# Contracting the feed-forward's last term over all 128 rows

## The chip, the cores and the metric

The kernel runs on the eight cores of one Trainium2 chip. Each core computes half of one of the four sequences, with no traffic between cores. The metric is the device time, in microseconds, of the slowest core. Below, TensorE is called PE (its weight loads PEld), VectorE DVE, ScalarE ACT, GpSimd POOL, and the queue that starts transfers SP.

## What is computed

A Macaron block: half a step of a local-attention network with two layers (called ffn1 here), global attention (attn), and half a step of the same local network again (ffn2). Each layer of the local network ends with a gated feed-forward of 682 hidden units:

```python
DIM = 256
HID = int(DIM * 4 * 2 / 3)          # 682
...
h = (h - mu) / jnp.sqrt(var + 1e-05) * lg + lb
h = h @ w1 + b1
a, g = jnp.split(h, 2, axis=-1)
h = a * jax.nn.gelu(g, approximate=False)
x = x + h @ w2 + b2
```

The second product, `h @ w2 + b2`, contracts 682 hidden units. 682 is 5 x 128 + 42. The bias enters as one more unit whose activation is 1, so the last of the six terms has 42 + 1 = 43 rows.

## The kernel before

Tokens lie in tiles of 128. A core holds eight tiles; ffn1 works on all eight in both layers (16 tiles), ffn2 brings five of them to the end in both layers (10 tiles). Two neighbouring tiles make a group; a group that starts at an odd tile has one. That makes 8 groups in ffn1 and 6 in ffn2, with 26 tiles in all.

Every float32 product is made from three matmuls per term: each operand is split into a high part and a remainder, and `product` (lines 721 to 723) issues high x high, high x low and low x high for one term, then goes on to the next, all into one accumulator bank. One operand is loaded into the array first (a row of PEld in the trace), the other streams past it (the MATMUL row). In the trace a MATMUL row ends with its input: `43*128 43x256` means 43 rows by 128 columns loaded, and 43 rows by 256 columns streamed.

The work of a tile is cut into stages, and a table of numbers in `SCHEDULES` gives each stage a time. All engines walk through the same sorted list of stages, each issuing its own part of a stage in this order. The stages of the feed-forward are FA and FB (first product, in chunks of 128 hidden units, GELU on ACT, the gate on DVE at line 1190, the high part on ACT at line 1038, the low part on POOL at line 1295) and F2 (second product, `feed_forward_out`). F2 is for each tile of the group one product of 6 terms, 18 matmuls. Its activations `actT_hi` and `actT_lo` are 128 x 6 x 256, its weights `w2_hi` and `w2_lo` are 128 x 6 x 256. Of chunk 5 (`HF`), only rows 0 to 41 are activations, and row 42 is the constant 1 for the bias; the product reads 43 rows of it.

Between F2 and the stages around it PE changes to other work: transposes (lines 729 and 847), rough scores whose maxima DVE takes (line 750, released by DVE line 1142), scores and values of the attention (lines 772 to 789). Where other engines aren't ready, PE waits in its queue.

The constant row is written once in ffn1 and once in ffn2, in a stage called TAIL, by DVE: it sets 32 rows (32 to 63) of chunk 5 to 1 in the high part and to 0 in the low part. The chunks later overwrite rows 0 to 41. The weights of the last term come in as their own piece ("2", HF, KH): two transfers into rows 0 to 42 of a staging slot, then a copy of 43 x 256 on ACT (line 949) and a subtraction of the same shape on DVE (line 1091).

`Constants` are made at the start on POOL: among them the identity `ident`. Its last step is a copy at line 223, after which the semaphore `done` is raised; PE's first stage waits for it.

Of the kernel before, what the change touches and what calls it, by code (L numbers as in the profile page):

```python
# [15 lines left out]
F32 = mybir.dt.float32  # L16
# [7 lines left out]
P = 128  # L24
# [224 lines left out]
def local_block(nc, phase, c, signals, chains, x_tile, x_rest, w, rope, layers, schedule, x_0=None, result=None,  # L249
                prelude=None, after=None):  # L250
# [11 lines left out]
    _, NT, D = x_tile.shape  # L262
# [7 lines left out]
    HF = HID // P  # L270
    HT = HID - HF * P
    KH = HF + 1
    FT = 2
    FN = FT * P
# [98 lines left out]
    with ExitStack() as ctx:  # L373
# [66 lines left out]
        actT_hi, actT_lo = (sb(f"actT_{p}", [P, KH, FN], F32R) for p in ("hi", "lo"))  # L440
        w1_hi, w1_lo = (sb(f"w1_{p}", [P, KD, 2 * HID], F32R) for p in ("hi", "lo"))
        w2_hi, w2_lo = (sb(f"w2_{p}", [P, KH, D], F32R) for p in ("hi", "lo"))
# [6 lines left out]
        def weights_in(piece):  # L449

            _, kind, i, k = pieces[piece]
            room_of = staged[:, piece % SLOTS, :]
            if kind == "qkv":
                cols = slice(i * SLOT, (i + 1) * SLOT)
                return room_of, wqkv_hi[:, k, cols], wqkv_lo[:, k, cols]
            if kind == "o":
                rows = slice(i * 2, i * 2 + 2)
                return room_of[:, 0:2 * D].rearrange("p (c n) -> p c n", c=2), wo_hi[:, rows, :], wo_lo[:, rows, :]
            if kind == "1":
                cols = slice(i * HID, (i + 1) * HID)  # L460
                return room_of[:, 0:HID], w1_hi[:, k, cols], w1_lo[:, k, cols]
            if i == HF:
                tail = slice(0, HT + 1)
                return room_of[tail, 0:D], w2_hi[tail, HF, :], w2_lo[tail, HF, :]
            return (room_of[:, 0:(k - i) * D].rearrange("p (c n) -> p c n", c=k - i), w2_hi[:, i:k, :], w2_lo[:, i:k, :])

        work_ps = [pb(f"work_ps{n}", [P, 512]) for n in range(4)]
# [45 lines left out]
        def run():  # L513
# [102 lines left out]
            def wait_for_rest(engine, seen):  # L616

                if after and not seen:
                    seen.append(True)
                    engine.wait_ge(*after.ended)  # L620


            def sync(sp):
# [23 lines left out]
                def load_piece(n):  # L647
                    layer, kind, i, k = pieces[n]
                    room_of, arrived = weights_in(n)[0], piece_in[n % SLOTS]
                    if kind == "qkv":  # L650
                        load(arrived, room_of, of("wqkv", layer)[k * P:(k + 1) * P, i * SLOT:(i + 1) * SLOT])
                    elif kind == "o":
                        load(arrived, room_of, of("wo", layer)[i * 2 * P:(i + 1) * 2 * P, :]
                             .rearrange("(c p) n -> p c n", p=P))
                    elif kind == "1":
                        load(arrived, room_of, of("w1", layer)[k * P:(k + 1) * P, i * HID:(i + 1) * HID])
                    elif i == HF:

                        load(arrived, room_of[0:HT, :], of("w2", layer)[HF * P:HID, :])
                        load(arrived, room_of[HT:HT + 1, :], of("b2", layer))  # L660
                    else:
                        load(arrived, room_of, of("w2", layer)[i * P:k * P, :].rearrange("(c p) n -> p c n", p=P))
# [54 lines left out]
            def tensor(eng):  # L717
                def product(out, parts):

                    for k, (ahi, alo, bhi, blo) in enumerate(parts):  # L720
                        eng.matmul(out, ahi, bhi, start=(k == 0), stop=False)  # L721
                        eng.matmul(out, ahi, blo, start=False, stop=False)  # L722
                        last = eng.matmul(out, alo, bhi, start=False, stop=(k == len(parts) - 1))  # L723
                    return last
# [80 lines left out]
                def feed_forward_out(f):  # L805
                    for t in range(len(groups[f])):
                        bank, cols = work.fill(eng, ("z", f, t)), slice(t * P, (t + 1) * P)
                        if t == 0:
                            eng.wait_ge(act_lo.semaphore, act_lo.value((f, KH - 1)))
                        parts = []  # L810
                        for m in range(KH):
                            n = P if m < HF else HT + 1
                            parts.append((actT_hi[0:n, m, cols], actT_lo[0:n, m, cols], w2_hi[0:n, m, :],
                                          w2_lo[0:n, m, :]))
                        product(bank[:, 0:D], parts).then_inc(work_ready, 1)

                for stage, n, *part in plan:
# [83 lines left out]
                    if stage == "F2":  # L901
                        eng.wait_ge(piece_split, splits + pieces_until(layer_of(groups[n][0]), "2"))
                        feed_forward_out(n)
# [22 lines left out]
            def scalar(eng):  # L926
# [10 lines left out]
                for stage, n, *part in plan:  # L937
                    if stage == "WS":
                        layer, kind, _, _ = pieces[n]
                        source, hi, _ = weights_in(n)  # L940
                        eng.wait_ge(piece_in[n % SLOTS], piece_count(n))
                        if kind != "qkv":
                            wait_for_rest(eng, rest)
                        if layer > 0:

                            done, f = first_of(layer) - 1, last_group[layer - 1]
                            work.wait_filled(eng, {"qkv": ("qkv", done, 1), "o": ("y", done), "1": ("a", f, KH - 1),
                                                   "2": ("z", f, len(groups[f]) - 1)}[kind])
                        eng.activation(hi, source, ACT.Copy).then_inc(piece_hi, 1)
# [98 lines left out]
            def vector(eng):  # L1048
# [26 lines left out]
                for stage, n, *part in plan:  # L1075
# [12 lines left out]
                    if stage == "WS":  # L1088
                        source, hi, lo = weights_in(n)
                        eng.wait_ge(piece_hi, base(piece_hi) + n + 1)  # L1090
                        eng.tensor_tensor(lo, source, hi.bitcast(F32), ALU.subtract).then_inc(piece_split, 1)  # L1091
                    if stage == "TAIL":

                        wait_for_rest(eng, rest)
                        tail = slice(HT // 32 * 32, (HT // 32 + 1) * 32)
                        eng.memset(actT_hi[tail, HF, :].bitcast(F32), 1.0)
                        eng.memset(actT_lo[tail, HF, :].bitcast(F32), 0.0)
                    if stage == "H":
                        low((stage, n))
                    if stage == "A1":  # L1100
# [215 lines left out]
            for n in range(N_TILES):  # L1316
                t = slot(n)
                if last_layer(n):
# [3 lines left out]

            end = N_TILES - 1
            part = Part(timed, sync, tensor, scalar, vector, gpsimd)
            part.banks_left = {"work": [work.last(n) for n in range(4)], "s": [sc.last(0)],
                               "st": [st.last(n) for n in range(2)], "o": [ov.last(0)]}
# [24 lines left out]
            -0.044, 0.991, 2.065, 2.972, 3.975, 4.975, 5.975, 6.975, 8.159, 9.153, 10.181, 11.181, 12.187,  # L1351
            13.187, 14.184, 15.182],
        "once": [
            ("TAIL", -1.566), ("SET", 0.778)],
        "extra": [
],
        "moved": [
# [960 lines left out]
```

## Time and profile before

| | us |
|---|---|
| median of 3 runs | 1106.1 (1105.7 to 1107.6) |
| the profiled run | 1114.6 |
| span of its slowest core (2), first to last instruction | 1112.8 |
| spans of the eight cores | 1095.2 to 1112.8 |
| mean granted TensorE clock, core 2 / core 4 | 0.860 / 0.897 |
| busy on core 2: PE / PEld | 888.2 / 745.3 |
| busy on core 2: DVE / ACT / POOL | 654.8 / 545.3 / 444.4 |

The profile is one execution, 8.5 us longer than the median; 1.8 us of its time lie outside the span. A row of the timeline gives the start, the duration, engine, line, operation, and in brackets the idle time before it and who ended it. Matmuls overlap, so what one costs PE is not its duration but the distance from its start to the start of the next. The granted clock is 1.00 at full speed (2.4 GHz) and 0.50 at the lower level (1.2 GHz); stretches of 0.81 are seen too.

### The profile page before, as it was taken

To read this page: it belongs to the slowest core of one execution; us is meant where nothing else is said; L and a number is where in the kernel's file an instruction comes from. 1 tells how busy PE (TensorE), PEld (TensorE's weight loads), DVE (VectorE), ACT (ScalarE), POOL (GpSimd) and SP (SyncE) were. 2 spreads that over 40 slices of the span, in tenths; PEclk is the share of its full clock that TensorE was granted. 3 is DMA by queue.
4 is the path that set the end of the run, shared out by engine and by line. 5 is a ranking of instruction groups with operands and counts; after the bars stand their busy time and mean duration, and the time that the engine had idled before them with its cause. 6 is when DMAs were issued, how large, how long until landed. Compare 5 with 4: busy or idle time off the path is not lost. (4 is left out here: it accounts for less than half of the span.)

```text
span 1112.8 us, 16787 instructions; the slowest of 8 cores (1095.2 to 1112.8 us)
## 1 busy us (share of the span) xinstructions
PE 888.2 (80%) x5841; PEld 745.3 (67%) x5841; DVE 654.8 (59%) x1832; ACT 545.3 (49%) x986; POOL 444.4 (40%) x585
## 2 busy tenths in 40 slices
PE   1479987988988888667888897995588886788996
PEld 1368886978777888656555554554467785667996
DVE  4777746566767653677888774124776425666342
ACT  2454654556565654324365756652464533454442
POOL 4766643645546522534212000026743124754121
PEclk9768877899999999968689998996798977777787
DMA  7220001000020012001000014000111200100000
GB/s 157 64 54 8 8 8 54 8 8 8 12 63 14 3 39 61 5 1 48 1 1 1 2 33 86 1 1 1 30 47 39 52 11 12 48 20 4 5 11 20
DMA packets 46980, 29.18 MB, mean 26 GB/s; under 512 B 29854, under 2 KB 42288, under 8 KB 46896
## 3 DMA queue, kind: packets, MB, share of 16 engines
q1 hardware_dynamic: 46896, 28.10, 9.9%
q8 instruction: 48, 0.79, 0.3%
q14 instruction: 36, 0.29, 0.1%
HBM read 25.73 MB, written 0.66 MB: 24 GB/s over the span
## 5 line engine op out<-in xcount | busy, mean ns | idle before, releaser
L1295 POOL TENSOR_TENSOR ffn_actT_lo<-ffn_act,ffn_actT_hi 128x256 fp32r<-128x256 f32 (+1 forms) x84 | 57.8, 694 | 148.9 <-ACT ffn_actT_hi L1038 148.3
L721 PE MATMUL ffn_work_ps<-ffn_hnT_hi,ffn_w_hi 128*128 128x256 f32 (+1 forms) x336 | 101.3, 302 | 12.6 <-DVE ffn_kA L1052 5.3
L989 ACT ACTIVATE ffn_probs<-ffn_st_ps 128x512 f32<-128x512 f32 (+1 forms) x108 | 59.6, 558 | 101.6 <-PE ffn_st_ps L775 100.8
L2062 DVE CUSTOM_DVE_ANT_0 attn_s_ps<-attn_s_ps,attn_rough_mask 128x512 f32<-128x512 f32 (+3 forms) x160 | 91.3, 629 | 17.4 <-PE attn_s_ps L1717 17.3
L723 PE MATMUL ffn_work_ps<-ffn_hnT_hi,ffn_w_lo 128*128 128x256 f32 (+1 forms) x336 | 98.9, 295 | 0.0
L722 PE MATMUL ffn_work_ps<-ffn_hnT_lo,ffn_w_hi 128*128 128x256 f32 (+1 forms) x336 | 98.7, 294 | 0.0
L721 PE MATMUL ffn_work_ps<-ffn_wqkv_hi,ffn_hT_hi 128*128 128x512 f32 x160 | 77.5, 485 | 22.0 <-DVE ffn_hT_lo L1052 15.0
L1264 POOL TENSOR_TENSOR ffn_inv<-ffn_inv,minus_half 128x8 f32<-128x8 f32 x53 | 89.7, 1692 | 4.4
L1700 PE MATMUL attn_st_ps<-attn_qT,attn_kT 128*128 128x256 f32 x288 | 77.8, 354 | 12.7 <-ACT attn_qT L1942 7.3
L1190 DVE SCALAR_TENSOR_TENSOR ffn_act<-ffn_work_ps,ffn_b,ffn_act 128x256 f32<-128x256 f32 (+1 forms) x84 | 38.7, 463 | 76.7 <-PE ffn_work_ps L723 49.3
L789 PE MATMUL ffn_o_ps<-ffn_v,ffn_probs 128*128 128x65 f32 x416 | 83.3, 292 | 0.0
L774 PE MATMUL ffn_st_ps<-ffn_qA,ffn_kA 128*128 128x256 f32 (+1 forms) x216 | 83.2, 386 | 0.0
L750 PE MATMUL ffn_s_ps<-ffn_kA,ffn_qA 128*128 128x256 f32 (+1 forms) x208 | 51.0, 330 | 39.6 <-DVE ffn_top L1142 35.7
L1700 PEld LDWEIGHTS attn_st_ps<-attn_qT,attn_kT 128*128 128x128 f32 x288 | 53.7, 207 | 36.9 <-ACT attn_probs L1897 17.0
L1142 DVE CUSTOM_DVE_ANT_0 ffn_s_ps<-ffn_s_ps,band 128x256 f32<-128x256 f32 (+1 forms) x176 | 69.0, 433 | 15.4 <-PE ffn_s_ps L750 15.2
L1283 POOL CAST ffn_kB<-ffn_kA 64x512 fp32r<-64x512 f32 x54 | 32.8, 607 | 108.9 <-ACT ffn_kA L935 108.9
L721 PEld LDWEIGHTS ffn_work_ps<-ffn_hnT_hi,ffn_w_hi 128*128 128x128 f32 x336 | 65.1, 194 | 16.2 <-DVE ffn_kA L1052 6.2
L787 PE MATMUL ffn_o_ps<-ffn_v,ffn_probs 128*128 128x65 f32 x368 | 75.2, 289 | 0.0
L1897 ACT ACTIVATE attn_probs<-attn_st_ps 128x512 f32<-128x512 f32 x96 | 55.2, 596 | 35.9 <-PE attn_st_ps L1709 23.0
L722 PE MATMUL ffn_work_ps<-ffn_wqkv_lo,ffn_hT_hi 128*128 128x512 f32 x160 | 71.8, 449 | 0.0
L723 PE MATMUL ffn_work_ps<-ffn_wqkv_hi,ffn_hT_lo 128*128 128x512 f32 x160 | 70.7, 442 | 0.0
L772 PE MATMUL ffn_st_ps<-band_bf,ident_bf 128*128 128x256 bf16 (+1 forms) x192 | 57.7, 300 | 14.8 <-ACT ffn_qB L997 8.7
(210 smaller groups left out, 2731.0 us busy)
## 6 DMA issues: line engine op xcount, KB each, us to landing
ffn_staged<-in_L_ffn_wqkv SPq DMA_DIRECT2D x16, 384.0 KB, 5.7
ffn_staged<-in_L_ffn_w SPq DMA_DIRECT2D x16, 341.0 KB, 3.7
ffn_rot<-in_rope_local SPq DMA_DIRECT2D x27, 128.0 KB, 4.1
ffn_staged<-in_L_ffn_wo SPq DMA_DIRECT2D x8, 256.0 KB, 4.8
ffn_x_shift<-x_tile SPq DMA_DIRECT2D x26, 63.5 KB
ffn_staged<-in_L_ffn_w SPq DMA_DIRECT2D x4, 384.0 KB, 3.5
x_tile<-in_L_attn_x SPq DMA_DIRECT2D x8, 128.0 KB, 4.0
ffn_staged<-in_L_ffn_w SPq DMA_DIRECT2D x4, 256.0 KB, 4.7
```

Source lines behind the costliest of these rows:

```text
L721: eng.matmul(out, ahi, bhi, start=(k == 0), stop=False)
L722: eng.matmul(out, ahi, blo, start=False, stop=False)
L723: last = eng.matmul(out, alo, bhi, start=False, stop=(k == len(parts) - 1))
L774: eng.matmul(out3, kA[:, h, a, :], queries(qA, h), start=False, stop=False)
L787: eng.matmul(out[:, m, :], probs[:, (j - 1) % 2, h, P:2 * P], v1[:, of_v(j - 1), h, :], start=True, stop=False)
L789: last = eng.matmul(out[:, m, :], probs[:, j % 2, h, 0:P], v1[:, of_v(j), h, :], start=starts(j), stop=True)
L989: eng.activation(probs[:, n % 2, h:h2 + 1:h2 - h, mine], st.of(use)[:, :, mine], ACT.Exp).then_inc(st.freed(use), 1)
L1142: last = eng.tensor_tensor_reduce(rough, rough, band[:, keys], 1.0, MASKED, ALU.add, ALU.max, top[:, n % 2, h:h + 1])
L1264: chain.step(eng.tensor_tensor(inv[:, n % 2, mine], inv[:, n % 2, mine], c["minus_half"][:, mine], ALU.pow))
L1295: eng.tensor_tensor(actT_lo[0:rows, m, 0:width], act[0:rows, m % 2, 0:width], actT_hi[0:rows, m, 0:width].bitcast(F32), ALU.subtract)\
L1700: last = eng.matmul(bank[:, m * PT:(m + 1) * PT], kT[:, h // 2, j * P:(j + 1) * P], qT[:, h // 2, h % 2, n % 2, :], start=True, stop=not m ...
L2062: last = eng.tensor_tensor_reduce(keys, keys, mask, 1.0, MASKED, ALU.add, ALU.max, to)
```

## The change

The last term contracts all 128 rows. For that three things differ: the product passes all rows of each operand; the weights' last piece is split into high and low over all 128 rows (the transfers still bring 43; below them the slot holds numbers of an earlier piece); and TAIL writes chunk 5 whole: column 42 of the identity, repeated over 256 columns, so that row 42 is 1 and all others 0, and zeros over all rows of the low part. Since TAIL now reads the identity, it waits in ffn1 for the constants and stands later in the order.

```diff
             if i == HF:
-                tail = slice(0, HT + 1)
-                return room_of[tail, 0:D], w2_hi[tail, HF, :], w2_lo[tail, HF, :]
+
+                return room_of[:, 0:D], w2_hi[:, HF, :], w2_lo[:, HF, :]
...
                         for m in range(KH):
-                            n = P if m < HF else HT + 1
-                            parts.append((actT_hi[0:n, m, cols], actT_lo[0:n, m, cols], w2_hi[0:n, m, :],
-                                          w2_lo[0:n, m, :]))
+                            parts.append((actT_hi[:, m, cols], actT_lo[:, m, cols], w2_hi[:, m, :], w2_lo[:, m, :]))
...
                         wait_for_rest(eng, rest)
-                        tail = slice(HT // 32 * 32, (HT // 32 + 1) * 32)
-                        eng.memset(actT_hi[tail, HF, :].bitcast(F32), 1.0)
-                        eng.memset(actT_lo[tail, HF, :].bitcast(F32), 0.0)
+                        if prelude:
+                            prelude.wait(eng)
+                        eng.tensor_copy(actT_hi[:, HF, :], c["ident"][:, HT:HT + 1].to_broadcast([P, FN]))
+                        eng.memset(actT_lo[:, HF, :].bitcast(F32), 0.0)
...
         "once": [
-            ("TAIL", -1.566), ("SET", 0.778)],
+            ("TAIL", -1.000), ("SET", 0.778)],
```

On PE the order of instructions is the same. On DVE it moves at one place, the start of ffn1. DVE's first instructions before (the table of TAIL puts its two writes ahead of the first tile's statistics):

```order
1 L1073 MEMSET ffn_x_shift 1x128
2 L1074 MEMSET ffn_v_69 128x48
3 L1096 MEMSET ffn_actT_hi 32x256
4 L1097 MEMSET ffn_actT_lo 32x256
5 L1081 BN_STATS ffn_x_bn<-x_tile 128x6
6 L1083 BN_AGGR ffn_x_mv<-ffn_x_bn 128x2
7 L1086 TENSOR_SCALAR x_tile<-x_tile,ffn_x_mv,ffn_x_rstd 128x256
```

DVE's first instructions after the change:

```order
1 L1071 MEMSET ffn_x_shift 1x128
2 L1072 MEMSET ffn_v_69 128x48
3 L1079 BN_STATS ffn_x_bn<-x_tile 128x6
4 L1081 BN_AGGR ffn_x_mv<-ffn_x_bn 128x2
5 L1095 CAST ffn_actT_hi<-ident 128x256
6 L1096 MEMSET ffn_actT_lo 128x256
7 L1084 TENSOR_SCALAR x_tile<-x_tile,ffn_x_mv,ffn_x_rstd 128x256
```

The two writes now stand between the first tile's statistics and its normalisation, and have 128 rows in place of 32.

## Rows read from the trace of the kernel before

**Rows 1.** The page, part 1: busy us, share of span, instructions.

```profile
PE 888.2 (80%) x5841; PEld 745.3 (67%) x5841; DVE 654.8 (59%) x1832; ACT 545.3 (49%) x986; POOL 444.4 (40%) x585
```

**Rows 2.** Timeline of PE, an F2: start, duration (us), engine, line, operation.

```profile
228.40 0.28 PE L723 MATMUL ffn_work_ps<-ffn_w_hi,ffn_actT_lo 128*128 128x256 f32 x1
228.61 0.38 PE L721 MATMUL ffn_work_ps<-ffn_w_hi,ffn_actT_hi 43*128 43x256 f32 x1
228.84 0.28 PE L722 MATMUL ffn_work_ps<-ffn_w_lo,ffn_actT_hi 43*128 43x256 f32 x1
228.95 0.27 PE L723 MATMUL ffn_work_ps<-ffn_w_hi,ffn_actT_lo 43*128 43x256 f32 x1
229.16 0.38 PE L721 MATMUL ffn_work_ps<-ffn_w_hi,ffn_actT_hi 128*128 128x256 f32 x1
229.38 0.28 PE L722 MATMUL ffn_work_ps<-ffn_w_lo,ffn_actT_hi 128*128 128x256 f32 x1
229.50 0.28 PE L723 MATMUL ffn_work_ps<-ffn_w_hi,ffn_actT_lo 128*128 128x256 f32 x1
...
231.46 0.28 PE L723 MATMUL ffn_work_ps<-ffn_w_hi,ffn_actT_lo 43*128 43x256 f32 x1
231.67 0.28 PE L772 MATMUL ffn_st_ps<-band_bf,ident_bf 128*128 128x256 bf16 x1
```

**Rows 3.** Timeline of PE, first product's chunk 5: 42 columns loaded in place of 128.

```profile
1097.49 0.30 PE L723 MATMUL ffn_work_ps<-ffn_hnT_hi,ffn_w_lo 128*128 128x256 f32 x1
1097.62 0.30 PE L721 MATMUL ffn_work_ps<-ffn_hnT_hi,ffn_w_hi 128*42 128x256 f32 x1
```

**Rows 4.** Timeline of PE, the last group's F2, granted clock 0.50 there.

```profile
1104.19 0.41 PE L723 MATMUL ffn_work_ps<-ffn_w_hi,ffn_actT_lo 128*128 128x256 f32 x1
1104.54 0.58 PE L721 MATMUL ffn_work_ps<-ffn_w_hi,ffn_actT_hi 43*128 43x256 f32 x1
1104.92 0.41 PE L722 MATMUL ffn_work_ps<-ffn_w_lo,ffn_actT_hi 43*128 43x256 f32 x1
1105.13 0.32 PE L723 MATMUL ffn_work_ps<-ffn_w_hi,ffn_actT_lo 43*128 43x256 f32 x1
```

**Rows 5.** Groups by form, PE line 721 of F2: busy us, mean ns.

```profile
L721 PE MATMUL ffn_work_ps<-ffn_w_hi,ffn_actT_hi 128*128 128x256 f32 x130 | 39.7, 306 | 6.7 <-POOL ffn_actT_lo L1295 5.5 <-ACT ffn_v L964 1.3
...
L721 PE MATMUL ffn_work_ps<-ffn_w_hi,ffn_actT_hi 43*128 43x256 f32 x26 | 10.4, 399 | 0.0
```

**Rows 6.** Busy by windows, cores 2, 4, 2, 4: PE, PEld, DVE, ACT, POOL, clock.

```profile
0.00:231.12 231.12, 169.95 (x980) 148.32 (x980) 146.76 (x378) 111.15 (x190) 132.03 (x180) 0.81 0.18 44
0.00:226.50 226.50, 162.24 (x979) 139.35 (x980) 144.86 (x378) 111.04 (x190) 131.66 (x180) 0.88 0.18 44
924.30:1107.40 183.10, 151.28 (x941) 137.59 (x940) 88.55 (x243) 80.62 (x155) 75.21 (x95) 0.76 0.05 15
917.40:1089.90 172.50, 134.99 (x940) 122.05 (x939) 88.21 (x243) 80.33 (x155) 75.66 (x95) 0.89 0.05 16
```

**Rows 7.** PE's longest waits, 165 to 470 us: total us, times, longest.

```profile
PE ffn_work_ps L729 <- DVE ffn_top L1142: 11.7, 7, 6.8
```

**Rows 8.** Timeline of POOL and DVE at the program's start.

```profile
5.42 0.40 POOL L223 CAST band_edge_T<-ffn_act 128x256 bf16<-128x256 f32 x1 [1.90 <-DMA edge_keep<-in_edge_keep]
...
6.23 0.57 POOL L1224 TENSOR_TENSOR ffn_x_rstd<-ffn_x_rstd,minus_half 128x1 f32<-128x1 f32 x1
6.83 0.41 DVE L1086 TENSOR_SCALAR x_tile<-x_tile,ffn_x_mv,ffn_x_rstd 128x256 f32<-128x256 f32 x1 [3.36 <-POOL ffn_x_rstd L1224]
```

**Rows 9.** Timeline of DVE around TAIL in ffn2.

```profile
768.37 0.27 DVE L1097 MEMSET ffn_actT_lo<- 32x256 f32 x1
...
774.37 0.69 DVE L1052 TENSOR_TENSOR ffn_qB<-ffn_work_ps,ffn_qA 64x512 fp32r<-64x512 f32 x1 [5.72 <-ACT ffn_qA L935]
```

**Rows 10.** Groups by form, ACT's copy at 128 and 42 rows.

```profile
L1038 ACT ACTIVATE ffn_actT_hi<-ffn_act 128x256 fp32r<-128x256 f32 x60 | 24.6, 410 | 9.7 <-DVE ffn_act L1190 9.7
...
L1038 ACT ACTIVATE ffn_actT_hi<-ffn_act 42x256 fp32r<-42x256 f32 x12 | 5.0, 417 | 5.9 <-DVE ffn_act L1190 5.6
```

## The prediction

> **What bounds the kernel now.** I read the page's busy shares first. PE is busy 888.2 us, 80% of the span, DVE 59%, ACT and POOL less [rows 1]. No stage is PE alone: PE waits here and there for maxima from DVE (11.7 us in seven waits between 165 and 470 us, the largest item of its waits [rows 7]). So PE sets most of the pace, and a microsecond of PE is worth something under a microsecond of time.
>
> How much, the cores tell, because two of them ran the same stretch at different granted clocks. Up to the second F2 group's end, core 2 (clock 0.81) took 231.1 us with PE busy 170.0 us, core 4 (0.88) 226.5 with 162.2: 4.6 us of time for 7.7 of PE, 0.60. From 924 us to the last product core 2 (0.76) took 183.1 us with 151.3 busy, core 4 (0.89) 172.5 with 135.0: 10.6 for 16.3, 0.65 [rows 6]. DVE, ACT and POOL did the same work in both. I take 0.6 for the whole kernel. The attention between, where nothing changes, has no part in it.
>
> Then the timeline of PE in F2, start to start. Between two terms of 128 rows a matmul starts 0.12 us after the one before (229.38 to 229.50). Into the term of 43 rows it is 0.21 and then 0.23; within it 0.11; out of it 0.21 and then 0.22 [rows 2]. The three matmuls of 43 rows are as long as others once they run, but going to them and coming back costs time. At the lower clock the same step reads 0.35 and 0.38, against 0.21 within the term [rows 4]. The groups by form say that it holds for all 26: the first matmul of 43 rows lasts 399 ns in the mean, that of 128 rows 306 [rows 5]. A change in the count of columns does not do this: from 128 to 42 loaded columns the distance is 0.13 us, although the stretch isn't one of full clock [rows 3].
>
> The Trainium skill (TensorEngine Tiling (Array Packing), Key Properties) says that changing the tiling mode drains the engine. By that rule a term of 43 rows, which fits into half of the array's rows, would be a change of mode, and the rows above agree for rows of the array; for columns [rows 3] they don't, since 42 columns go in without a gap.
>
> **The change part by part.** *The product (removes two switches for each tile).* An entry costs (0.21 - 0.12) + (0.23 - 0.12) = 0.20 us, an exit into another product (0.21 - 0.12) + (0.22 - 0.12) = 0.19, an exit into other work 0.09 (231.46 to 231.67 is 0.21) [rows 2]. There are 26 entries, 14 exits into a product, 11 into other work, and after the last there is nothing. That makes 5.2 + 2.7 + 1.0 = 8.9 us. If an exit into other work hid a second step too, it would be 11 x 0.10 = 1.1 more, 10.0. Four exits lie ahead of a wait of PE and may be worth nothing (0.5 less). An entry at the lower clock costs (0.35 - 0.21) + (0.38 - 0.21) = 0.31 in place of 0.20 [rows 4]; about 8 of the 26 lie in slower stretches, mostly at 0.81, which adds some 0.3. I take 9.0 us of PE, between 8.4 and 10.3. What the added rows cost: nothing in the array's own pace, since within the term 43 rows start every 0.11 to 0.12 us as 128 rows do [rows 2].
>
> What of this is on the path: 9.0 x 0.6 = 5.4 us. The last group's F2 is wholly on it, since nothing else is left to do. It has two entries (0.31 and 0.20) and one exit (about 0.15), 0.66 us, of which 40% isn't in the 5.4 yet: 0.26 more. Together 5.7 us.
>
> *The weights' last piece.* ACT's copy of 256 columns lasts 410 ns at 128 rows and 417 at 42 [rows 10], so four pieces of 128 rows cost what they did. I take the same for DVE's subtraction, whose work goes by columns too; no row here has it at both heights, and even 0.3 us each, four times, is 1.2 us on an engine that is 59% busy. Nothing is queued differently.
>
> *TAIL in ffn1 (moved, and a wait added).* DVE now waits for the constants, which are done when the copy at 5.42 ends, at 5.82 us. Behind this wait stands the first tile's normalisation, and behind that PE's first transposes. But the normalisation waits in any case for POOL's root, which POOL issues after the constants and ends at 6.80 [rows 8]. Between 5.82 and 6.80 DVE has 0.98 us for the two writes. A write of 32 x 256 lasts 0.27 us [rows 9], a DVE pass that reads and writes 128 x 256 in that place 0.41 [rows 8], so the pair is 0.68 us and hides, with 0.3 us left. If the copy were twice as long, the start would slip by 0.1 us. SP issues nothing in this stage, POOL nothing, and the statistics of the first tile come earlier than they did, but their result is taken up by POOL only after the constants. Zero, between -0.1 and +0.3.
>
> *TAIL in ffn2.* Same place in the order, one write longer by 0.14 us. DVE is idle for 5.72 us soon after [rows 9]. Zero.
>
> *The sum* against the profiled run: span 1112.8 - 5.7 = 1107.1, and with the 1.8 us around it 1108.9. That run was 8.5 us longer than the median; stretches at 0.81 can account for it [rows 6]. Off the median: 1106.1 - 5.7 = **1100.4 us**. About 0.2%, or 2.2 us, is what a measurement of this kernel can tell from no change.
>
> **The rivals.** *Rows don't matter to PE.* The Trainium skill (TensorE: Matmul & The Clock Gate, LDWEIGHTS) says that a load of 32 rows takes the same time as one of 128, since columns set it. By that page alone nothing would change. As a mechanism of this kernel: the gap would belong to the last term's place, or to its operands in memory, and stay when it has 128 rows; time 1106.1. For it: within the term the distances are those of full rows [rows 2]. Against it: the exit costs as much as the entry, and by then all operands are old. Chance 0.07.
>
> *The freed PE time turns into waits.* F2 is dense, and the first thing that PE does after it is often held by DVE's maxima [rows 7] or by ACT. If only the last group and a quarter of the rest came through, it would be 0.66 + 8.3 x 0.25 = 2.7 us: 1103.4, and with less 1104.5. Against it: the 0.60 and 0.65, though a clock acts on all of PE's work and this change on F2 alone. Chance 0.13.
>
> *All of it comes through, and more.* With 10.3 us and a PE that is held less, and perhaps a product less at the lower clock (18 matmuls at 0.21 against 0.12 us [rows 2, 4], 1.6 us): 1106.1 - 10.3 = 1095.8 down to 1094.2. Chance 0.19.
>
> *Slower: the granted clock falls for longer.* PE works with fewer gaps, and 85 more rows carry numbers past it. In the profiled run core 2 had 0.76 from 924 us on where core 4 had 0.89, and took 10.6 us more for it [rows 6]. If such a stretch came to the slowest core in the timed runs too, the time would be 1100.4 + 10.6 = 1111. It decides from about half of that stretch on (5.7 us): less still leaves a gain. Against it: the three runs lie within 1.9 us of each other, 7 us below the profiled one, so they seldom have it; and 78 of some 5800 matmuls change. Chance 0.08, of which 0.06 ends slower and 0.02 about equal.
>
> **How the numbers follow.** The forecast (a gain of 3 to 8.5 us, 1097.6 to 1103.1) has what is left, 0.53. Faster by over 0.2%: 0.53, 0.19 and half of the second rival, 0.06, make 0.78. Within 0.2%: 0.07 + 0.07 + 0.02 = 0.16. Slower: 0.06. The range reaches from 1095.0 to 1106.5: it leaves out the clock rival (0.08) and the lowest end of the third (some 0.05).
>
> **What would show it.** In the changed kernel's timeline, every start in an F2 should be 0.12 us after the one before at full clock, through the last term and out of it; the first matmul of the last term should be as long as its neighbours (0.28 in place of 0.38). If it still shows 0.21 and 0.23, the first rival holds. Two F2 products should take 36 x 0.12 = 4.3 us in place of some 4.9. PE's busy time hardly tells, as the gaps aren't idle in it. The waits of PE for DVE's maxima should grow by what doesn't come through, some 3 us over all. The first transposes should still start at 7.3 us, and the last F2 should be 0.66 us shorter for the same clock. The prediction would be wrong if the cost of a switch were an effect of something else in the program's order, or if the distance between matmuls of 128 rows grew.

## The result, and the profile after

| | before | after |
|---|---|---|
| median of 13 runs each, us | 1106.9 | 1103.1 (1102.0 of the 11 undisturbed) |
| ratio to before, 95% interval | | 0.9952 (0.9935 to 0.9968) |
| a second set, same kernel (e7_after), us | 1107.4 | 1098.5, ratio 0.9926 (0.9911 to 0.9941) |
| mean span of the eight cores, us | 1101.0 to 1101.6 | 1093.5 and 1092.6 |
| mean granted clock over all cores | 0.894 | 0.897 and 0.898 |
| slowest core over the mean, us | 4.1 | 6.2 and 4.5 |

By these ratios the change makes the kernel faster by 5.3 us in one set of runs and 8.2 in the other. Ratios, means, and the medians in the table of experiments leave out runs in which one die was disturbed, with a lower granted clock and a longer time on its cores (3 of 27 runs of the kernels with 65 or more rows, 12 of 88 of the kernel before). The mean span, over all eight cores and all these runs of a kernel, is steadier than the time of the slowest core (its error is 0.2 to 0.6 us), and the experiments are read by it too. It fell by 7.5 and 8.6 us. For the first set the spans of the kernel before were not kept, so the 7.5 sets it against 1101.0 of a later set.

The head of the page of the changed kernel (span, then busy time by engine):

```profile
span 1100.2 us, 16787 instructions; the slowest of 8 cores (1087.2 to 1100.2 us)
## 1 busy us (share of the span) xinstructions
PE 864.3 (79%) x5841; PEld 725.2 (66%) x5841; DVE 655.2 (60%) x1832; ACT 545.7 (50%) x986; POOL 445.6 (41%) x585
```

The profiled run of before had longer stretches at 0.81, so its 888.2 us of PE [rows 1] can't be set against 864.3; its core 4, which had none, shows 864.3 too. That equality is a coincidence of two clocks, 0.897 there and 0.890 here. The gap at a switch does count as busy, since the matmul after it is recorded as longer (0.38 in place of 0.28 us), so closing the gaps must lower this sum. Over all eight cores it does: with the same TAIL and weights' piece, 43 rows (e1_rows43 below) had PE busy for 869.4 us in the mean at clock 0.892, the changed kernel for 858.6 at 0.896.

The timeline of PE in the same F2 as [rows 2], in the changed kernel (start, duration, engine, line, operation):

```profile
225.13 0.28 PE L723 MATMUL ffn_work_ps<-ffn_w_hi,ffn_actT_lo 128*128 128x256 f32 x1
225.24 0.28 PE L721 MATMUL ffn_work_ps<-ffn_w_hi,ffn_actT_hi 128*128 128x256 f32 x1
225.35 0.28 PE L722 MATMUL ffn_work_ps<-ffn_w_lo,ffn_actT_hi 128*128 128x256 f32 x1
225.47 0.28 PE L723 MATMUL ffn_work_ps<-ffn_w_hi,ffn_actT_lo 128*128 128x256 f32 x1
225.58 0.28 PE L721 MATMUL ffn_work_ps<-ffn_w_hi,ffn_actT_hi 128*128 128x256 f32 x1
225.69 0.28 PE L722 MATMUL ffn_work_ps<-ffn_w_lo,ffn_actT_hi 128*128 128x256 f32 x1
...
227.51 0.28 PE L723 MATMUL ffn_work_ps<-ffn_w_hi,ffn_actT_lo 128*128 128x256 f32 x1
227.62 0.28 PE L772 MATMUL ffn_st_ps<-band_bf,ident_bf 128*128 128x256 bf16 x1
```

The last term of the first tile is the second to fourth row. Into it, within it and out of it every start comes 0.11 to 0.12 us after the one before, where [rows 2] had 0.21, 0.23, 0.21 and 0.22; the way into other work is 0.11 in place of 0.21.

What happens at the switch shows in the weight loads. In the kernel before (core 2, timeline of PEld, around the first rows of [rows 2]):

```profile
228.29 0.19 PEld L723 LDWEIGHTS ffn_work_ps<-ffn_w_hi,ffn_actT_lo 128*128 128x128 f32 x1
228.61 0.18 PEld L721 LDWEIGHTS ffn_work_ps<-ffn_w_hi,ffn_actT_hi 43*128 43x128 f32 x1
228.72 0.19 PEld L722 LDWEIGHTS ffn_work_ps<-ffn_w_lo,ffn_actT_hi 43*128 43x128 f32 x1
...
229.15 0.19 PEld L721 LDWEIGHTS ffn_work_ps<-ffn_w_hi,ffn_actT_hi 128*128 128x128 f32 x1
```

Between matmuls of one height a load starts with the matmul before its own and so runs 0.11 to 0.12 us ahead (load 228.29, its matmul 228.40). The first load of another height starts only with its own matmul (228.61 and 228.61; 229.15 and 229.16). In the changed kernel the load of the last term starts at 225.13 and its matmul at 225.24. In the F2s at full clock, over all eight cores, the load leads its matmul by 0.11 to 0.12 us 2841 times and by nothing at all 260 switches; in e4_adjacent below it is the same. So at a switch the load isn't done ahead; why PE holds it back isn't shown.

The groups by form of the changed kernel have one row where [rows 5] had two:

```profile
L721 PE MATMUL ffn_work_ps<-ffn_w_hi,ffn_actT_hi 128*128 128x256 f32 x156 | 44.1, 283 | 7.7 <-POOL ffn_actT_lo L1294 6.2 <-ACT ffn_v L962 1.5
```

The last F2 of the program has 0.12 us throughout as well (1094.73, 1094.85, 1094.97 into its last term); this core was at full clock there, so that it is no measure of a saving against [rows 4].

The program's start, timeline of POOL and DVE, where [rows 8] stood:

```profile
5.33 0.40 POOL L223 CAST band_edge_T<-ffn_act 128x256 bf16<-128x256 f32 x1 [1.81 <-DMA edge_keep<-in_edge_keep]
5.77 0.29 DVE L1095 CAST ffn_actT_hi<-ident 128x256 fp32r<-128x256 f32 x1 [1.50 <-POOL band_edge_T L223]
...
6.06 0.27 DVE L1096 MEMSET ffn_actT_lo<- 128x256 f32 x1
6.23 0.57 POOL L1223 TENSOR_TENSOR ffn_x_rstd<-ffn_x_rstd,minus_half 128x1 f32<-128x1 f32 x1
6.84 0.41 DVE L1084 TENSOR_SCALAR x_tile<-x_tile,ffn_x_mv,ffn_x_rstd 128x256 f32<-128x256 f32 x1 [0.50 <-POOL ffn_x_rstd L1223]
```

TAIL's two writes lie between the constants and the end of POOL's root, take 0.56 us, and leave DVE 0.50 us idle. The normalisation starts at 6.84, as before at 6.83. A set of 128 rows lasts 0.27 us as one of 32 did.

PE's waits from 165 to 470 us in the changed kernel (total us, times, longest), against [rows 7]:

```profile
PE ffn_work_ps L729 <- DVE ffn_top L1141: 11.4, 7, 6.5
...
PE ffn_s_ps L750 <- DVE ffn_top L1141: 5.8, 7, 1.3
```

The first was 11.7, and the second 5.8, in the kernel before. In this stretch the time that PE was freed of has not turned into waits for DVE's maxima. Over the whole program a third of it has turned into waits. PE's idle time (span less busy time, mean of the eight cores of a profiled execution) is 233.1 to 233.5 us in the kernels with 43 and 64 rows (e1, e2 below) and 235.8 to 237.2 in those with 65, 96 and 128: 3.1 us more, known to some 0.5. Of these, 1.8 us stand right behind three F2 groups of ffn2, where PE then waits for DVE: 0.96, 2.5 and 1.8 us became 1.5, 3.2 and 2.4. One of them on core 4, in e1_rows43 and in the changed kernel:

```profile
972.17 0.55 PE L750 MATMUL ffn_s_ps<-ffn_kA,ffn_qA 128*128 128x256 f32 x1 [2.79 <-DVE ffn_top L1143]
971.86 0.55 PE L750 MATMUL ffn_s_ps<-ffn_kA,ffn_qA 128*128 128x256 f32 x1 [3.34 <-DVE ffn_top L1141]
```

### The profile page after: what moved, and what is told of

Its sections match the earlier page's. It is cut to its first block and busy times, and to the rows that moved or that the text cites. A ratio compares the mean times of both kernels' runs of the same rounds, so it can differ in the third digit from the quotient of the medians.

```text
span 1100.2 us, 16787 instructions; the slowest of 8 cores (1087.2 to 1100.2 us)
## 1 busy us (share of the span) xinstructions
PE 864.3 (79%) x5841; PEld 725.2 (66%) x5841; DVE 655.2 (60%) x1832; ACT 545.7 (50%) x986; POOL 445.6 (41%) x585
## 5 line engine op out<-in xcount | busy, mean ns | idle before, releaser
L721 PE MATMUL ffn_work_ps<-ffn_hnT_hi,ffn_w_hi 128*128 128x256 f32 (+1 forms) x336 | 98.8, 295 | 11.6 <-DVE ffn_kA L1050 5.7
L723 PE MATMUL ffn_work_ps<-ffn_hnT_hi,ffn_w_lo 128*128 128x256 f32 (+1 forms) x336 | 96.3, 288 | 0.0
L722 PE MATMUL ffn_work_ps<-ffn_hnT_lo,ffn_w_hi 128*128 128x256 f32 (+1 forms) x336 | 96.1, 287 | 0.0
L774 PE MATMUL ffn_st_ps<-ffn_qA,ffn_kA 128*128 128x256 f32 (+1 forms) x216 | 80.7, 375 | 0.0
L789 PE MATMUL ffn_o_ps<-ffn_v,ffn_probs 128*128 128x65 f32 x416 | 80.6, 284 | 0.0
L787 PE MATMUL ffn_o_ps<-ffn_v,ffn_probs 128*128 128x65 f32 x368 | 72.9, 281 | 0.0
L721 PEld LDWEIGHTS ffn_work_ps<-ffn_hnT_hi,ffn_w_hi 128*128 128x128 f32 x336 | 62.3, 185 | 15.7 <-DVE ffn_kA L1050 6.6
L750 PEld LDWEIGHTS ffn_s_ps<-ffn_kA,ffn_qA 128*128 128x128 f32 x208 | 34.7, 206 | 52.6 <-issue 36.4
```

The lines of the kernel that those rows point to most:

```text
L750: last = eng.matmul(out, qA[:, h, i % RQ, :], keys, start=True, stop=True)
L774: eng.matmul(out3, kA[:, h, a, :], queries(qA, h), start=False, stop=False)
L787: eng.matmul(out[:, m, :], probs[:, (j - 1) % 2, h, P:2 * P], v1[:, of_v(j - 1), h, :], start=True, stop=False)
L789: last = eng.matmul(out[:, m, :], probs[:, j % 2, h, 0:P], v1[:, of_v(j), h, :], start=starts(j), stop=True)
```

## The experiments

All kernels in one table; "PE" is the working of PE's time against the changed kernel, from the distances of the timeline, and "idle" PE's idle time in the profiled execution, mean of the eight cores (236.4 in the changed kernel and its likes).

| kernel | runs | median us | ratio to before (95%) | mean span | clock | PE, us | idle, us |
|---|---|---|---|---|---|---|---|
| e1_rows43 | 10 | 1106.9 | 1.0002 (0.9989 to 1.0016) | 1101.1 | 0.894 | +9.0 | 233.5 |
| e2_rows64 | 9 | 1106.0 | 0.9994 (0.9980 to 1.0009) | 1100.1 | 0.895 | +9.0 | 233.1 |
| e11_rows65 | 1 | 1101.0 | | 1093.3 | 0.895 | 0 | 236.0 |
| e3_rows96 | 6 | 1100.2 | 0.9936 (0.9903 to 0.9969) | 1093.1 | 0.898 | 0 | 237.2 |
| e4_adjacent | 12 | 1103.0 | 0.9965 (0.9953 to 0.9977) | 1097.3 | 0.897 | +5.5 | 235.1 |
| e9_dose1 | 9 | 1110.4 | 1.0033 (1.0022 to 1.0043) | 1103.5 | 0.895 | +10.1 | 234.2 |
| e5_dose | 4 | 1121.6 | 1.0128 (1.0115 to 1.0142) | 1114.1 | 0.889 | +20.3 | 230.9 |
| e6_noterm | 3 | 1096.4 | 0.9906 (0.9891 to 0.9921) | 1091.9 | 0.889 | -9.3 | 238.9 |
| e8_packed | 6 | 1101.8 | 0.9949 (0.9936 to 0.9962) | 1093.2 | 0.896 | -3.1 | 239.1 |
| e10_keep | 8 | 1099.0 | 0.9914 (0.9894 to 0.9935) | 1089.9 | 0.911 | fillers | 218.4 |
| e12_keep_noterm | 4 | 1089.6 | 0.9838 (0.9823 to 0.9853) | 1084.3 | 0.911 | -9.3, fillers | 220.5 |

e5, e6, e9 and e12 leave hidden units out of the sum; they serve for timing alone.

### Which part of the change, and which count of rows

e1_rows43, against the changed kernel:

```diff
                         for m in range(KH):
-                            parts.append((actT_hi[:, m, cols], actT_lo[:, m, cols], w2_hi[:, m, :], w2_lo[:, m, :]))
+                            n = P if m < HF else HT + 1
+                            parts.append((actT_hi[0:n, m, cols], actT_lo[0:n, m, cols], w2_hi[0:n, m, :],
+                                          w2_lo[0:n, m, :]))
```

> The changed kernel with one thing undone: the product's last term contracts 43 rows again, while TAIL's new place and writes and the 128-row weights' piece stay. Theory (the cost is PE's switch between matmuls of 43 and of 128 rows): the timeline of F2 shows 0.21 and 0.23 us into the last term and 0.21 and 0.22 out of it again, and the time is that of the kernel before, 1106 to 1107.5 us (ratio 0.999 to 1.001). Rival (the gain came from TAIL or the weights' piece): it stays at the changed kernel's 1102 us, ratio 0.995.

Ratio 1.0002. All of the gain sits in the product; TAIL and the weights' piece are worth nothing that can be measured.

e2_rows64, e3_rows96 and e11_rows65 are the same edit with another number; against e1_rows43, e2_rows64 is:

```diff
-                            n = P if m < HF else HT + 1
+                            n = P if m < HF else 64
```

> The changed kernel with 64 rows in the last term. If the gap comes from the half array that a short term uses (up to 64 rows), it stays whole: 0.21 and 0.23 us in, 0.21 and 0.22 out, time 1106 to 1107.5 us. If it came from an odd count of rows (43), it goes: 0.12 us all through, time about 1102 us.

> The changed kernel with 96 rows in the last term, which is neither half nor the whole. If the gap belongs to a count of up to 64 rows, it is gone: 0.12 us all through and about 1102 us (ratio 0.995). If any count below 128 brings it, 0.21 and 0.23 us in, 0.21 and 0.22 out, and 1106 to 1107.5 us.

> The changed kernel with 65 rows in the last term, one more than half of the array. If half the array is the border, the gaps are gone: 0.12 us into, within and out of the term, as with 96 and 128 rows. If the border lies between 65 and 96: 0.21 and 0.23 in, 0.21 and 0.22 out.

PE's timeline of e2_rows64, the first tile of the second group's F2:

```profile
221.50 0.28 PE L723 MATMUL ffn_work_ps<-ffn_w_hi,ffn_actT_lo 128*128 128x256 f32 x1
221.70 0.39 PE L721 MATMUL ffn_work_ps<-ffn_w_hi,ffn_actT_hi 64*128 64x256 f32 x1
221.93 0.28 PE L722 MATMUL ffn_work_ps<-ffn_w_lo,ffn_actT_hi 64*128 64x256 f32 x1
...
222.05 0.27 PE L723 MATMUL ffn_work_ps<-ffn_w_hi,ffn_actT_lo 64*128 64x256 f32 x1
222.25 0.39 PE L721 MATMUL ffn_work_ps<-ffn_w_hi,ffn_actT_hi 128*128 128x256 f32 x1
222.48 0.28 PE L722 MATMUL ffn_work_ps<-ffn_w_lo,ffn_actT_hi 128*128 128x256 f32 x1
```

And that of e11_rows65:

```profile
225.49 0.28 PE L723 MATMUL ffn_work_ps<-ffn_w_hi,ffn_actT_lo 128*128 128x256 f32 x1
225.61 0.28 PE L721 MATMUL ffn_work_ps<-ffn_w_hi,ffn_actT_hi 65*128 65x256 f32 x1
225.73 0.28 PE L722 MATMUL ffn_work_ps<-ffn_w_lo,ffn_actT_hi 65*128 65x256 f32 x1
...
225.97 0.28 PE L721 MATMUL ffn_work_ps<-ffn_w_hi,ffn_actT_hi 128*128 128x256 f32 x1
```

At 64 rows the gaps are there in full (0.20 and 0.23 in, 0.20 and 0.23 out); one row more, and all distances are 0.12. 96 rows look like 65. So the odd count has no part in it, and the border is at half of the array. The time follows: 64 rows are the kernel before, 96 rows the changed one. Counts below 43 were not tried.

### A cost per switch, or per short term

e4_adjacent, against the kernel before:

```diff
-                        for m in range(KH):
+                        for m in range(KH) if t == 0 else (HF, *range(HF)):
                             n = P if m < HF else HT + 1
```

> The kernel before (43 rows, TAIL as before) with one thing changed: the second tile of each group of two begins with its 43-row term, so that the two 43-row terms stand next to each other. Theory (the cost is paid per switch, not per short term): in the twelve groups of two the second product's entry (0.20 us) and one exit into other work (0.09) go, the distance from the first product's 43-row term to the second's is 0.12 us, and PE is freed of 12 x 0.29 = 3.5 us; with 0.6 of it on the path some 2 us, ratio 0.998 (0.996 to 1.000). Rival (the cost sticks to each term of 43 rows): nothing changes, ratio 1.000, and each 43-row term still has its 0.21 and 0.23.

PE's timeline of e4_adjacent, the end of the first tile's product and the start of the second's:

```profile
223.75 0.28 PE L723 MATMUL ffn_work_ps<-ffn_w_hi,ffn_actT_lo 128*128 128x256 f32 x1
223.96 0.39 PE L721 MATMUL ffn_work_ps<-ffn_w_hi,ffn_actT_hi 43*128 43x256 f32 x1
224.18 0.27 PE L722 MATMUL ffn_work_ps<-ffn_w_lo,ffn_actT_hi 43*128 43x256 f32 x1
224.30 0.28 PE L723 MATMUL ffn_work_ps<-ffn_w_hi,ffn_actT_lo 43*128 43x256 f32 x1
224.42 0.28 PE L721 MATMUL ffn_work_ps<-ffn_w_hi,ffn_actT_hi 43*128 43x256 f32 x1
224.53 0.28 PE L722 MATMUL ffn_work_ps<-ffn_w_lo,ffn_actT_hi 43*128 43x256 f32 x1
...
224.85 0.39 PE L721 MATMUL ffn_work_ps<-ffn_w_hi,ffn_actT_hi 128*128 128x256 f32 x1
```

Six matmuls of 43 rows stand in a row, and only the first and the one after the last pay; from the first tile's short term to the second's it is 0.12 us. The cost is per switch. The size was expected at 2 us and came out at 3.9 by the ratio and 3.7 for the mean span (1101.0 to 1097.3), for 3.5 us of PE: as much as all of it, not 0.6.

### How much of PE's time comes through

e5_dose puts two short terms inside each product, e9_dose1 one (its condition is `m == 2`). e5_dose against the changed kernel:

```diff
-                            parts.append((actT_hi[:, m, cols], actT_lo[:, m, cols], w2_hi[:, m, :], w2_lo[:, m, :]))
+                            n = HT + 1 if m in (1, 3) else P
+                            parts.append((actT_hi[0:n, m, cols], actT_lo[0:n, m, cols], w2_hi[0:n, m, :],
+                                          w2_lo[0:n, m, :]))
```

> The changed kernel (last term at 128 rows) with terms 1 and 3 of every F2 product cut to 43 rows, which leaves 85 of 128 hidden units of these two chunks out of the sum. That makes 52 entries and 52 exits, all between terms of one product: 52 x 0.39 = 20.3 us of PE more than the changed kernel, 11.3 more than the kernel before. Theory (a switch costs 0.39 us there and back, and 0.6 of PE's time comes through): 12 us over the changed kernel's 1102, 1114 us, ratio to before 1.006. Rival (nearly all of it comes through in F2): 1120 to 1122 us, ratio 1.013. Rival (most is absorbed in PE's waits, a quarter comes through): 1107 us, ratio 1.000.

> The changed kernel with one term cut to 43 rows, but the third and not the last, which leaves 85 of 128 hidden units of that chunk out of the sum. Its 26 entries and 26 exits all lie inside a product: 26 x 0.39 = 10.1 us of PE more than the changed kernel, 1.1 more than the kernel before. Theory (what counts is the switch, wherever it stands, and the size comes from PE's time): that much of PE again, so 1107 to 1109 us, ratio to before 1.000 to 1.002, mean of all cores' spans 1101 to 1103 us. Rival (the cost belonged to the last place of the product): the changed kernel's 1098.5 to 1102, ratio 0.993 to 0.995, mean of the spans 1093.

PE's timeline of e9_dose1, its third term:

```profile
222.02 0.28 PE L723 MATMUL ffn_work_ps<-ffn_w_hi,ffn_actT_lo 128*128 128x256 f32 x1
222.22 0.39 PE L721 MATMUL ffn_work_ps<-ffn_w_hi,ffn_actT_hi 43*128 43x256 f32 x1
222.45 0.28 PE L722 MATMUL ffn_work_ps<-ffn_w_lo,ffn_actT_hi 43*128 43x256 f32 x1
...
222.77 0.39 PE L721 MATMUL ffn_work_ps<-ffn_w_hi,ffn_actT_hi 128*128 128x256 f32 x1
222.99 0.28 PE L722 MATMUL ffn_work_ps<-ffn_w_lo,ffn_actT_hi 128*128 128x256 f32 x1
```

The same 0.20 and 0.23, and 0.20 and 0.22 out: the place in the product doesn't matter to the gap. The sizes again exceed 0.6. Against the changed kernel's mean span (1093.0, between the two sets) one dose of 10.1 us adds 10.5, and two of 20.3 add 21.1. The second theory of e5_dose, nearly all comes through, gave 1120 to 1122 us; measured 1121.6.

e6_noterm takes away matmuls in place of gaps:

```diff
-                        for m in range(KH):
+                        for m in range(HF):
```

> The changed kernel without the last term of F2, which leaves 42 hidden units and the bias out of the sum. PE has 78 matmuls less at 0.12 us, 9.3 us. With 0.6 of it coming through: 5.6 us under the changed kernel, 1096.5 us, ratio to before 0.990. If nearly all comes through: 1093, ratio 0.987; if a quarter: 1099.7, ratio 0.993.

The two measures part here. By the mean span, 1091.9, it is only 1.1 us under the changed kernel for 9.3 us of matmuls, less than the quarter that was the smallest case. By the time it is as expected for 0.6: median 1096.4, ratio 0.9906. The ratio is 5.1 us under the changed kernel's first set and 2.2 under its second, which was run beside e6. The slowest core stood only 3.1 us over the mean here, against 6.2 and 4.5 in the changed kernel, and only three runs count. What else changed is the granted clock: 0.889 after 0.897.

### The clock's part

e10_keep sets matmuls that nobody reads ahead of six of PE's long waits, against the changed kernel:

```diff
         "extra": [
+            (45, "A2", 0), (32, "M", 6)],          # ffn1
...
         "extra": [
+            (14, "A2", 0), (42, "A2", 1), (35, "A2", 6), (24, "A2", 7)],          # ffn2
```

> The changed kernel with 192 extra matmuls of 256 bf16 columns whose result nobody reads, put ahead of six of PE's longest waits (45 and 32 in ffn1; 14, 42, 35 and 24 in ffn2). The runs so far show 5 to 8 us less span of a core for 0.01 more mean granted clock, and the stretches of 0.50 begin after such waits. Theory (the part of the gain that 0.6 of PE's time doesn't explain comes with the granted clock): where the waits are filled, the stretches at 0.50 that follow get fewer, the mean clock rises from 0.897 to 0.905 or more, and the spans fall by 5 us or so, 1094 to 1098 us, ratio 0.987 to 0.992. Rival (the clock doesn't follow PE's waits, or the fillers overrun them): clock unchanged, time 1100 to 1106, ratio 0.994 or more.

A row of busy times by window (PE, PEld, DVE, ACT, POOL, then the clock) of the changed kernel (e7_after, core 4), where it waits for the first tiles of ffn2's second layer:

```profile
915.00:955.00 40.00, 24.63 (x135) 21.64 (x136) 16.94 (x45) 17.09 (x35) 24.25 (x28) 0.79 0.06 18
```

The same window of e10_keep, core 4 (the eight cores have 0.79 to 0.83 there in e7_after, 0.87 to 0.96 in e10_keep):

```profile
915.00:955.00 40.00, 30.64 (x209) 26.85 (x210) 18.80 (x48) 18.66 (x39) 26.19 (x31) 0.96 0.06 19
```

There the clock rises from 0.79 to 0.96. Elsewhere the fillers ended too early; PE's timeline of e10_keep at the second tile of ffn2:

```profile
758.97 4.75 PE L45 MATMUL ffn_work_ps<-band_bf,ident_bf 128*128 128x256 bf16 x42
767.86 1.94 PE L729 MATMUL ffn_work_ps<-ident,ffn_qk_tok 128*128 128x128 f32 x8 [4.14 <-POOL ffn_qk_tok L1272]
769.45 0.78 PE L721 MATMUL ffn_work_ps<-ffn_wqkv_hi,ffn_hT_hi 128*128 128x512 f32 x1
```

A wait of 4.1 us was left, and the matmuls after it run at the lower level (0.78 us in place of 0.39). In all, the clock rose to 0.911, as the theory said, but the mean span fell by 3.1 us and not 5, for 0.013 of clock. The fillers weren't free: on core 4 they took 24.0 us of PE's busy time (line 45), while the idle time shrank by 18.0 in the mean, so that some 6 us fell outside the waits. The ratio, 0.9914, is better than the changed kernel's 0.9952 and 0.9926, but the intervals touch or overlap: that this version beats the changed kernel is likely from the mean span, and unclear from the time.

e12_keep_noterm joins the two edits.

> The kernel with 192 fillers ahead of PE's long waits, and without the last term of F2 (42 hidden units and the bias are left out of the sum). Without fillers the removal of the term took PE 9.3 us of work and gave the mean of the cores' spans only some 1 us (1091.9 after 1092.6 to 1093.5), at a mean clock of 0.889 after 0.897. Theory (the removed work was given back by a lower granted clock): with fillers the clock is held up better, at 0.903 or more, and the mean span falls by 4 to 8 us against the kernel with fillers and the term (1089.9), to 1082 to 1086 us. Rival (past the changed kernel PE isn't what the F2 stages wait for): the mean span stays within 2 us of 1089.9.

With the clock at 0.911 in both, removing the term takes the mean span from 1089.9 to 1084.3, 5.6 us for 9.3 of matmuls: 0.60 (0.5 to 0.7; by the ratio of the slowest cores it is 8.4 us). Without fillers it took 1.1.

One account fits all these steps. Take PE's time, take off what PE's idle time grew by, and set the rest against the mean span (us; a minus is time added; the last column but one is known to about 1 us):

| step | PE's time | idle grew by | left | mean span fell by | beyond it | clock |
|---|---|---|---|---|---|---|
| before to changed | 8.8 | 3.1 | 5.7 | 7.5 and 8.6 | 1.8 and 2.9 | +0.003 to 0.004 |
| before to e4 | 3.5 | 1.8 | 1.7 | 3.7 | 2.0 | +0.003 |
| changed to e9 | -10.1 | -2.2 | -7.9 | -10.5 | -2.6 | -0.003 |
| changed to e5 | -20.3 | -5.5 | -14.8 | -21.1 | -6.3 | -0.008 |
| changed to e6 | 9.3 | 2.5 | 6.8 | 1.1 | -5.7 | -0.008 |
| e10 to e12 | 9.3 | 2.1 | 7.2 | 5.6 | -1.6 | 0.000 |

Waits take up a fifth to a half of what PE gains or loses. The rest differs from the span by 6 to 9 us for 0.01 of clock, in the clock's direction; only the last row has 1.6 us without a change of clock. That is the size to be expected: 0.01 of mean clock over 1095 us is 22 us more at 0.50 in place of 1.00, and PE, busy for 0.78 of the time, does some 8.5 us less of work in them (an estimate from these numbers). So gaps taken out gained by the clock, and matmuls taken out lost by it. Why fewer matmuls lower the clock here, while fewer gaps raise it (0.894 to 0.897), is only argued: in both cases the clock goes with how densely PE works.

### A version that should have been better

e8_packed writes the low part of the last term's activations to rows 64 to 105 of the high part's tile, with a second copy of the high weights in these rows, so that two matmuls over 128 rows do the work of three. Against the changed kernel, its core:

```diff
-                        last = eng.matmul(out, alo, bhi, start=False, stop=(k == len(parts) - 1))
+                        if alo is not None:
+                            last = eng.matmul(out, alo, bhi, start=False, stop=(k == len(parts) - 1))
...
+                        if pieces[n][1:3] == ("2", HF):
+                            last = eng.activation(w2_hi[P // 2:P // 2 + HT + 1, HF, :], source, ACT.Copy)
...
+                            low = actT_lo[0:rows, m, 0:width] if m < HF else actT_hi[P // 2:P // 2 + rows, m, 0:width]
+                            eng.tensor_tensor(low, act[0:rows, m % 2, 0:width],
...
+                            if m >= HF - 1:
+                                eng.wait_ge(act_lo.semaphore, act_lo.value((n, m)))
```

> The changed kernel with the last term in two matmuls in place of three: the low part of the activations is written to rows 64 to 105 of the same tile as the high part, and the high weights stand there a second time, so that one matmul over 128 rows does high x high and low x high. PE has 26 matmuls less at 0.12 us, 3.1 us, 1.9 us with 0.6 of it; POOL waits for its own last result at two places of each group, 28 times some 0.1 us, of which only what delays the F2 of the last group counts. About 1100.5 us, ratio to before 0.9935 to 0.994. If POOL's waits count fully: 1102, ratio 0.995.

Ratio 0.9949, mean span 1093.2: nothing gained. The expected 1.9 us did not come. PE's idle time grew by 2.7 us (239.1 after 236.4), nearly all of the 3.1 saved. Which wait it is was not tried apart.

e7_after is the changed kernel again, run beside e5, e6 and e8.

> The changed kernel again, on the same chip as the others of this group: 1102 us, ratio 0.995 (0.9935 to 0.9968 before).

It gave 0.9926 (0.9911 to 0.9941), just outside of what was expected. In the mean span the two sets differ by 0.8 us, in the slowest core's distance to the mean by 1.7. Which cores are caught by a longer stretch at the lower clock varies from run to run, and the time is that of the unluckiest.

## Why the prediction was right, and where it wasn't

The time, 1103.1 and 1098.5 us, lies on both sides of the 1100.4 that was forecast, and the direction and range hold. The step from PE's time to the path doesn't: it took the 0.6 that PE's waits leave as all that comes through, and had no term for the granted clock going up.

- *The gap belongs to the switch between 43 and 128 rows.* Right. e1 brings it back alone, e4 moves it, e9 puts it elsewhere, e11 and e2 fix its border.
- *8.9 to 9.0 us of PE.* Right. The entries and the exits that no wait follows close to 0.11 to 0.12 us. On core 4, whose clock was at its upper level in the F2s of both traces, the 20 products that no wait follows took 6.8 us less up to the next instruction, 0.34 each; by 26 that is 8.8. Some 0.5 of it comes of six products whose matmuls start every 0.113 us in place of 0.118, for which the forecast had no term.
- *0.6 of it comes through.* This is the step that failed. In the mean span 7.5 and 8.6 us came of 9.0, that is 0.83 and 0.96; e4 gave 3.7 of 3.5, e9 10.5 of 10.1, e5 21.1 of 20.3. Its first half was right: waits were to take some 3 us, and PE's idle time grew by 3.1, which leaves 5.7 of 8.8, 0.65. What was missing is the clock. The sum took it as given (one rival had 1.6 us for a rise, another a loss), while with the gaps taken out it went up from 0.894 to 0.897 and 0.898. In the table above 1.8 and 2.9 us go with that; that the clock is their cause is worked out there from its size, and the row of e12 leaves 1.6 us that it doesn't explain. The 0.60 and 0.65 of [rows 6] came of two cores at two clocks, with PE's busy time already lengthened by the clock, so they price PE's time and leave out what the change itself does to the clock.
- *0.6 for the whole kernel.* Not so either. From the first F2 to the last one of ffn1 (mean of eight cores) the kernels with 43 and 64 rows took 342.1 us and those with 65, 96 and 128 took 335.0: 7.1 us for 14 products, whose gaps are 4.8 us of PE. All the rest, with 12 products, took 758.9 and 758.4 us, 0.4 less with an error of 0.8; there the idle time grew by 2.2 us. The forecast's second stretch with 0.65, from 924 us on, lies in this rest.
- *PE's busy time would hardly tell, as the gaps aren't idle in it.* The reverse follows: because a gap counts as busy, the busy time must fall by it, and over eight cores it does.
- *That the time still fitted* is partly luck. The slowest core stood farther from the mean than before, by 2.1 us in the first set and 0.4 in the second, which hid a part of the larger gain. The forecast had no term for it.
- *TAIL, the weights, the start.* Right: 0.56 us of writes (forecast 0.68) in a slot of 0.98, PE's first transposes at 7.30 us as before (core 4 after, core 2 before), and e1's ratio of 1.0002.
- *The rivals.* "Rows don't matter to PE" fell with the first timeline: they don't for a matmul within its run (43, 64, 65 and 128 rows all start every 0.11 to 0.12 us), but they do at the switch. The rule of the Trainium skill (TensorEngine Tiling (Array Packing), Key Properties) is that a change of mode drains the engine, and the same page (Available Configurations) lists modes of 64 rows beside the full 128. For rows the traces agree, with the border between 64 and 65, at a price of 0.20 us in and 0.19 out; that PE drains in this time isn't seen, only that the next load isn't done ahead. "The freed time turns into waits" happened for a third of it, mostly behind F2 groups of ffn2 (in ffn1 it was 0.9 us). "All of it comes through, and more" gave a time that is too low, but it alone had matmuls that leave the lower clock. The clock moved, but upward; the longer stretch at a lower clock was not more frequent than before.

## What to carry to other kernels

In this kernel (256 columns of float32) a matmul over 43 or 64 rows cost nothing by itself, but each change between it and a full-height one cost PE 0.2 us, where the next weights are not loaded ahead. Contract zeros up to 65 rows or more, or put the short ones next to each other. To price a microsecond of PE, ask two things: which waits follow, and so take up a part of it (a third here), and what the edit does to the granted clock. Gaps taken out gained 2 to 3 us by the clock here, matmuls taken out lost some 6. Where eight cores run and the slowest counts, judge small changes by the mean span of the cores as well, and say so where the two disagree, as for e6 and e12.

## What the runs showed of the hardware that was not expected

- The border of the switch is sharp: 64 rows pay 0.20 and 0.23 us in, 65 rows 0.12 and 0.12.
- The first weight load of another height starts with its own matmul (228.61) and not with the one before, as loads of one height do.
- Loading 42 columns in place of 128 has no such cost: 0.13 us in [rows 3], 0.12 in the median at full clock in the traces of before and after.
- The granted clock of the whole kernel fell from 0.897 to 0.889 when 78 of 5841 matmuls were removed, and rose to 0.911 with 192 fillers.
- Between the same matmuls at full clock the distance was 0.118 us in some F2s and 0.113 in others (21 starts in 2.38 us from 225.13 to 227.51 above; 0.118 in the last F2 of the same core). Over the eight cores of the profiled executions it was 0.113 in none of the 83 second products of a group before the change, which follow a switch, and in 15 of 96 after it. What sets it stays open.
